# The last key block of causal attention in a bank of its own, joined by VectorE, and weight casts moved to ScalarE

**Trace summary.** The page is one execution under the profiler, slowest core; times in us unless marked ns, Lnnn a source line. Parts: engine busy times, 40 slices in busy tenths (PEclk is TensorE's granted clock), DMA queues, the critical chain, the costliest instruction groups (busy, mean ns, idle before and its releaser), DMA issues.

```text
span 491.8 us, 8887 instructions
## 1 busy us (share of the span) xinstructions
PE 477.9 (97%) x3000; PEld 429.4 (87%) x3000; DVE 377.2 (77%) x971; ACT 302.4 (62%) x706; POOL 276.6 (56%) x369
## 2 busy tenths in 40 slices
PE   8999999999999999999999999999999999999993
PEld 7888988899888888888999999999999999899982
DVE  2775767785885498988878878878878896667896
ACT  2386436436645667765766766766776776655664
POOL 1344324313656556468786786786786797421363
PEclk9999999999999999999999999999999999999999
DMA  9912000020222003766755656756647646000002
GB/s 285 370 42 87 1 0 1 0 87 1 73 80 75 12 0 100 216 182 169 205 142 169 203 143 169 202 141 170 200 133 184 193 126 175 1 1 1 1 1 85
DMA packets 55629, 54.47 MB, mean 111 GB/s; under 512 B 3745, under 2 KB 50465, under 8 KB 55585
## 3 DMA queue, kind: packets, MB, share of 16 engines
q1 hardware_dynamic: 54496, 52.86, 37.4%
q10 hardware_dynamic: 1088, 1.05, 0.6%
HBM read 34.37 MB, written 19.53 MB: 110 GB/s over the span
## 4 chain that ended last, share of the span: by engine, by line
PE 81%; DVE 7%; ACT 4%; DMA 3%; issue 2%; POOL 1%; SPq 1%; ACTq 0%; DVEq 0%; POOLq 0%
PE bank L458 12%; PE bank L459 12%; PE bank L867 5%; PE bank L760 5%; PE bank L452 4%; PE bank L834 4%; PE bank L454 4%; PE bank L453 4%; PE bank L795 3%; PE bank L796 3%; PE bank L797 3%; PE bank L874 3%; PE bank L666 2%; PE bank L668 2%; PE bank L672 2%; PE bank L642 2%
## 5 line engine op out<-in xcount | busy, mean ns | idle before, releaser
L1141 ACT ACTIVATE PR<-SM,nmax 128x128 f32<-128x128 f32 (+3 forms) x128 | 72.1, 563 | 59.4 <-DVE nmax L1748 58.5
L1363 POOL TENSOR_TENSOR PT_lo<-MV,PT_hi 128x512 fp32r<-128x512 f32 (+1 forms) x96 | 84.8, 918 | 40.7 <-ACT PT_hi L1152 40.7
L1748 DVE CUSTOM_DVE_ANT_0 SM<-bank,causal 128x384 f32<-128x384 f32 (+3 forms) x102 | 54.2, 531 | 15.2 <-PE bank L797 12.6
L1307 POOL TENSOR_TENSOR E_lo<-E,E_hi 128x512 fp32r<-128x512 f32 x24 | 31.1, 1296 | 57.7 <-ACT E_hi L1051 57.3
L458 PE MATMUL bank<-XT_hi,W_hi 128*128 128x512 f32 x128 | 52.3, 409 | 1.0 <-ACT XT_hi L1015 0.9
L1767 DVE STREAM_TRANSPOSE BT<-PR 128x128 f32<-128x128 f32 (+1 forms) x100 | 48.2, 499 | 5.3 <-POOL PR L1347 3.3
L459 PE MATMUL bank<-XT_hi,W_lo 128*128 128x512 f32 x128 | 50.3, 393 | 0.0
L1152 ACT CAST PT_hi<-MV 128x512 fp32r<-128x512 f32 (+1 forms) x100 | 40.1, 451 | 0.8 <-DMA MV<-turned_dram 0.8
L760 PE MATMUL bank<-XT_lo,W_hi 128*128 128x512 f32 x128 | 39.8, 392 | 0.0
L1165 ACT ACTIVATE Z_hi<-bank,bias 128x512 fp32r<-128x512 f32 x31 | 21.4, 689 | 29.2 <-PE bank L834 29.1
L458 PE MATMUL bank<-PT_hi,V_hi 128*128 128x128 f32 (+3 forms) x130 | 38.5, 308 | 0.0
(11 more groups left out here) (210 smaller groups left out, 1538.1 us busy)
## 6 DMA issues: line engine op xcount, KB each, us to landing
MV<-turned_dram SPq DMA_DIRECT2D x100, 160.0 KB, 3.3
turned_dram<-BT SPq DMA_DIRECT2D x25, 384.0 KB, 2.9
stage<-pack SPq DMA_DIRECT2D x32, 256.0 KB, 4.2
turned_dram<-BT SPq DMA_DIRECT2D x25, 256.0 KB, 2.7
ln_dram<-Wq_sb SPq DMA_DIRECT2D x4, 512.0 KB, 2.6
Wk_sb<-ln_dram SPq DMA_DIRECT2D x16, 128.0 KB, 2.9
X<-x SPq DMA_DIRECT2D x2, 512.0 KB, 8.6
wraw<-wupT SPq DMA_DIRECT2D x1, 1024.0 KB, 10.0
```

The costliest lines, as they stand in the source:

```text
L1141: act.activation(PR[:, c, 0:(c + 1) * P], SM[:, c % 2, 0:(c + 1) * P], ACT.Exp, bias=nmax1[:, c:c + 1], scale=-1.0, accum_out=sum1[:, c:c ...
L1363: pool.tensor_tensor(by_quad(PT_lo[w % 2], c), moved_part(w, c), by_quad(PT_hi[w % 2], c), ALU.subtract).then_inc(mv_lo, 1)
L1748: dve.tensor_tensor_reduce(SM[:, c % 2, 0:n], s_bank(w, c)[:, 0:n], mask, 1.0, HIGHEST, ALU.add, ALU.min, nmax1[:, c:c + 1]).then_inc(s_ma ...
```

**Old kernel.**

| what | value |
|---|---|
| median of 3 runs (lowest to highest) | 493.93 us (493.33 to 494.09) |
| the profiled execution: its own time, its span | 493.55 us, 491.8 us |
| TensorE matmuls busy | 477.9 us, 97% |
| VectorE busy | 377.2 us, 77% |
| ScalarE busy | 302.4 us, 62% |
| GpSimd busy | 276.6 us, 56% |
| from 250 us to 285 us: TensorE, VectorE, ScalarE, GpSimd busy | 35.00, 28.85, 24.52, 26.01 us of 35.00 |
| waits of TensorE from 215 us to 410 us | one, 1.0 us (for GpSimd's PT_lo) |

**Task.**

```python
def _L1_attn_ref(x, W_Q, W_K, W_V, W_O, b_Q, b_K, b_V, b_O):
    q = jnp.einsum('bpd,hde->bphe', x, W_Q) + b_Q
    k = jnp.einsum('bpd,hde->bphe', x, W_K) + b_K
    v = jnp.einsum('bpd,hde->bphe', x, W_V) + b_V
    scores = jnp.einsum('bqhe,bkhe->bhqk', q, k) / ATTN_SCALE
    S = x.shape[1]
    causal = jnp.tril(jnp.ones((S, S), bool))
    scores = jnp.where(causal, scores, IGNORE)
    attn = jax.nn.softmax(scores, axis=-1)
    z = jnp.einsum('bkhe,bhqk->bqhe', v, attn)
    out = jnp.einsum('bqhe,hed->bqd', z, W_O) + b_O
    return out

x = x + _L0_attn_ref(_layernorm(x, axis=-1), ...)
x = x + _L0_ffn_ref(_layernorm(x, axis=-1), ...)
x = x + _L1_attn_ref(_layernorm(x, axis=-1), ...)
x = x + _L1_ffn_ref(_layernorm(x, axis=-1), ...)
```

**Change tried.** In windows 5 to 21 (17 of 32) the last key block of `attend` no longer goes to bank 6. Its high and low probabilities, now neighbours in one tile PT, are multiplied by the high part of V in one matmul of 256 columns into the unused second half of bank 3, and a 128-column matmul with the low part of V is added to the first of these halves. VectorE then sums the two halves into ZX in SBUF (step E, a reduction over pairs) and adds ZX to the last 128 columns of bank 6. ScalarE's Z_hi waits for that, and TensorE's next scores in bank 3 wait for the first of the two. Besides, for all pairs but the first ScalarE makes the three casts of the weights (steps G in its list), which VectorE did for six of the seven; GpSimd's and VectorE's subtractions wait for those casts.

```diff
@@ -160,12 +160,14 @@
 
         K_parts = sb("K_parts", [P, 2, 2, SEQ], F32R)
         K_hi, K_lo = K_parts[:, :, 0, :], K_parts[:, :, 1, :]
-        PT_hi = [sb(f"PT_hi{i}", [P, CT, SEQ], F32R) for i in range(2)]
-        PT_lo = [sb(f"PT_lo{i}", [P, CT, SEQ], F32R) for i in range(2)]
+        PT = [sb(f"PT{i}", [P, 2, CT, SEQ], F32R) for i in range(2)]
+        PT_hi = [PT[i][:, 0, :, :] for i in range(2)]
+        PT_lo = [PT[i][:, 1, :, :] for i in range(2)]
         SM = sb("SM", [P, 2, SEQ])
         SB = sb("SB", [P, P])
         PR = sb("PR", [P, CT, SEQ])
-        spacer("before_stationary", PHASES - MOVING_PHASE)
+        ZX = sb("ZX", [P, P])
+        spacer("before_stationary", 2 * PHASES - MOVING_PHASE - 4 * P)
         Q_hi = sb("Q_hi", [P, 2, SEQ], F32R)
         Q_lo = sb("Q_lo", [P, 2, SEQ], F32R)
         V_hi = sb("V_hi", [P, V_GROUPS * CT, 2 * DH], F32R)
@@ -242,6 +244,7 @@
         moved = [sem(f"moved{i}") for i in range(2)]
         mv_hi, mv_lo = sem("mv_hi"), sem("mv_lo")
         z_psum, z_hi, z_free = sem("z_psum"), sem("z_hi"), sem("z_free")
+        z_side, z_joined = sem("z_side"), sem("z_joined")
         o_psum, o_free = sem("o_psum"), sem("o_free")
 
         q_absmax, q_scale, q_inv, q_clip, q_round = (
@@ -265,9 +268,9 @@
         STEADY_PE = (steps("S0 Q0 S1 S2 O0 K1 S3 V2 B0"),
                      steps("S0 Q0 S1 S2 O0 K1 S3 V2 B0"))
         STEADY_ACT = (steps("S0 C3 C2 Q0 S1 C1 C0 S2 K1 S3 V2 B0"),
-                      steps("S0 C3 C2 Q0 S1 C1 C0 S2 K1 S3 V2 B0"))
-        STEADY_DVE = (steps("U2 S0 U3 Z0 W2 S1 Q0 S2 O0 G0 G1 G2 G3 R0 S3 K1 U0 U1 R1"),
-                      steps("U2 S0 U3 Z0 W2 S1 Q0 S2 O0 G0 G1 G3 R0 S3 K1 G2 U0 U1 R1"))
+                      steps("S0 C3 C2 Q0 S1 C1 C0 S2 G0 K1 G1 S3 V2 G2 B0"))
+        STEADY_DVE = (steps("U2 E0 S0 U3 Z0 W2 S1 Q0 S2 O0 R0 S3 K1 U0 U1 R1"),
+                      steps("U2 E0 S0 U3 Z0 W2 S1 Q0 S2 O0 G0 G3 R0 S3 K1 U0 U1 R1"))
         EVEN_PE = steps("T0 T1 S0 O0 T2 T3 S1 Q0 S2 O1 K1 A0 S3 V2")
         EVEN_ACT = steps("T0 T1 W2 S0 T2 T3 S1 Q0 S2 K1 A0 S3")
         EVEN_DVE = steps("T0 T1 S0 W2 O0 T2 T3 S1 Q0 S2 O1 R0 K1 S3 A0 R1")
@@ -302,7 +305,7 @@
             2: steps("S0 S1 U2 Q0 S2 U3 K1 S3 R0 V2 M1 M0 R1 U0 U1"),
             1: steps("U2 S0 U3 S1 Q0 S2 K1 S3 R0 R1 V2 U0 U1 B0"),
             0: steps("T0 T1 S0 S1 Q0 T2 T3 S2 K1 S3 R0 G0 R1 V2 U0 U1"),
-            LAST_MOVED: steps("U2 S0 U3 Z0 W2 S1 Q0 S2 O0 R0 S3 K1 R1"),
+            LAST_MOVED: steps("U2 E0 S0 U3 Z0 W2 S1 Q0 S2 O0 R0 S3 K1 R1"),
             WINDOWS - 6: steps("S0 Z0 W2 T0 T1 O0 S1 G3 T2 Q0 S2 T3 R0 K1 B0 S3 R1 A0"),
             WINDOWS - 5: EVEN_DVE,
             WINDOWS - 4: steps("T0 T1 S0 W2 O0 T2 T3 S1 L0 Q0 S2 O1 L1 R0 K1 S3 A0 R1 L2"),
@@ -335,11 +338,11 @@
 
         def cast_by_act(p):
 
-            return p == 1
+            return p >= 1
 
         def casts_before(p, part):
 
-            return 3 * p + part - (3 if p > 1 else 0)
+            return 3 * (p - 1 if cast_by_act(p) else p) + part
 
         def lows_by_dve(w):
 
@@ -360,6 +363,14 @@
         def t_bank(w, c):
 
             return bank[(6 if w == 0 else 4) + c % 2]
+
+        def last_block_aside(w):
+
+            return FIRST_MOVED + 4 <= w < LAST_MOVED - 3
+
+        def joined_windows(w):
+
+            return sum(last_block_aside(v) for v in range(w))
 
         def by_dma(w):
 
@@ -780,6 +791,8 @@
                     pe.wait_ge(pj_lo, 3 * w + 2)
                 if w == 0 and c == 2:
                     pe.wait_ge(prod_done, FFN_STEPS)
+                if c == 1 and last_block_aside(w - 3):
+                    pe.wait_ge(z_side, joined_windows(w - 2))
                 if w > 0:
                     pe.wait_ge(s_max, 4 * w + c - (3 if four_banks(w) else 1))
                 n = (c + 1) * P
@@ -821,7 +834,8 @@
                 pe.wait_ge(z_free, w + 1)
                 if h == 0:
                     pe.wait_ge(pj_lo, 6 * (g + 1))
-                for j in range(CT):
+                aside = last_block_aside(w)
+                for j in range(CT - aside):
                     v = (slice(None), CT * (g % V_GROUPS) + j, slice(h * DH, (h + 1) * DH))
                     high_mm(pe, bank[6][:, j * P:SEQ], V_hi[v], V_lo[v], PT_hi[w % 2][:, j, j * P:SEQ], j == 0,
                             share=True)
@@ -829,10 +843,17 @@
                     pe.wait_ge(mv_lo, CT * moved_windows(w + 1))
                 else:
                     pe.wait_ge(t_free, turns(w + 1))
-                for j in range(CT):
+                for j in range(CT - aside):
                     v = (slice(None), CT * (g % V_GROUPS) + j, slice(h * DH, (h + 1) * DH))
                     mm = pe.matmul(bank[6][:, j * P:SEQ], V_hi[v], PT_lo[w % 2][:, j, j * P:SEQ], start=False,
-                                   stop=(j == CT - 1), skip_group_check=True)
+                                   stop=(j == CT - aside - 1), skip_group_check=True)
+                if aside:
+                    pe.wait_ge(s_max, 4 * (w + 2) + 2)
+                    v = (slice(None), CT * (g % V_GROUPS) + CT - 1, slice(h * DH, (h + 1) * DH))
+                    pe.matmul(bank[3][:, 2 * P:4 * P].rearrange("p (a k) -> p a k", a=2), V_hi[v],
+                              PT[w % 2][:, :, CT - 1, (CT - 1) * P:SEQ], start=True, stop=False, skip_group_check=True)
+                    mm = pe.matmul(bank[3][:, 2 * P:3 * P], V_lo[v], PT_hi[w % 2][:, CT - 1, (CT - 1) * P:SEQ],
+                                   start=False, stop=True, skip_group_check=True)
                 mm.then_inc(z_psum, 1)
 
             def attend_half(r):
@@ -1162,6 +1183,8 @@
                 p, b, h = place(w)
                 g = w // 2
                 act.wait_ge(z_psum, w + 1)
+                if last_block_aside(w):
+                    act.wait_ge(z_joined, joined_windows(w + 1))
                 act.activation(Z_hi[g % 2][:, h, :], bank[6][:], ACT.Identity, bias=bias1[:, p, 4 + h:5 + h],
                                scale=1.0).then_inc(z_hi, 1)
 
@@ -1238,7 +1261,7 @@
                         z_high(w)
                     elif kind == "C":
                         moved_hi(w - 1, c)
-                    elif kind == "G":
+                    elif kind == "G" and (loads_k(w) or w == 0):
                         cast_weights(k_pair(w), c)
                     elif kind == "A":
                         z_high_half(c)
@@ -1313,7 +1336,7 @@
             def split_a(p, i):
 
                 if cast_by_act(p):
-                    pool.wait_ge(wa_act, i + 1)
+                    pool.wait_ge(wa_act, casts_before(p, i) + 1)
                 else:
                     pool.wait_ge(wa_hi, casts_before(p, i) + 1)
                 pool.tensor_tensor(W_lo[p % 2][:, i, :, :].rearrange("p k e -> p (k e)"),
@@ -1369,13 +1392,13 @@
                     moved_low(w - 1)
                 if loads_k(w):
                     split_a(PAIR_OF[(w + 3) // 2], 1)
-                    if cast_by_act(PAIR_OF[(w + 3) // 2]):
+                    if w == FIRST_MOVED:
                         split_a(PAIR_OF[(w + 3) // 2], 2)
                 normalise(w + 1, 0)
                 normalise(w + 1, 1)
                 if loads_o(w):
                     split_b(loads_o(w))
-                if loads_k(w) and not cast_by_act(PAIR_OF[(w + 3) // 2]):
+                if loads_k(w) and w > FIRST_MOVED:
                     split_a(PAIR_OF[(w + 3) // 2], 2)
                 if w == WINDOWS - 4:
                     rstd(6)
@@ -1655,7 +1678,7 @@
                 dve.wait_ge(ld_pack[part], 16 * p + 16)
                 if part == 0:
                     if cast_by_act(p):
-                        dve.wait_ge(wa_act, 1)
+                        dve.wait_ge(wa_act, casts_before(p, 0) + 1)
                     else:
                         dve.tensor_scalar(high, raw, -QSCALE, None, ALU.mult).then_inc(wa_hi, 1)
                         dve.wait_ge(wa_hi, casts_before(p, 0) + 1)
@@ -1773,6 +1796,18 @@
                 dve.tensor_tensor(by_quad(PT_lo[w % 2], c), moved_part(w, c), by_quad(PT_hi[w % 2], c),
                                   ALU.subtract).then_inc(mv_lo, 1)
 
+            def join_last_block(w):
+
+                if not last_block_aside(w):
+                    return
+                dve.wait_ge(z_psum, w + 1)
+                if joined_windows(w):
+                    dve.wait_ge(z_joined, joined_windows(w))
+                dve.tensor_reduce(ZX[:], bank[3][:, 2 * P:4 * P].rearrange("p (a k) -> p k a", a=2), AX.X,
+                                  ALU.add).then_inc(z_side, 1)
+                dve.wait_ge(z_side, joined_windows(w + 1))
+                dve.tensor_tensor(bank[6][:, 3 * P:4 * P], bank[6][:, 3 * P:4 * P], ZX[:], ALU.add).then_inc(z_joined, 1)
+
             def z_low(w):
                 p, b, h = place(w)
                 g = w // 2
@@ -1907,6 +1942,8 @@
                         z_low(w - 1)
                     elif kind == "Z":
```

(2 more changed lines are left out.)

**Outcome.** The kernel needs nearly the same time, 0.22% more.

| | before | after |
|---|---|---|
| median of 9 runs (lowest to highest) | 493.44 us (492.48 to 494.09) | 494.65 us (493.7 to 495.21) |
| span of the profiled execution | 491.8 us | 492.8 us |
| TensorE busy, 230 us to 400 us | 169.95 of 170.00 us | 168.85 of 170.00 us |
| VectorE busy, same stretch | 143.00 us | 147.19 us |
| ScalarE busy, same stretch | 118.05 us | 121.84 us |

The ratio is 1.0022, with a 95% interval of 1.0013 to 1.0031: slower, by about 1.1 us (the medians differ by 1.2 us). The interval lies wholly above 1, but the 0.2% set above is only just passed. TensorE, which had next to no gap in this stretch, now has some. Its granted clock in the stretch is 1.00 of full speed in both profiles, so the clock does not make the difference.

A forecast was written before the change was run, and what follows sets the result against it. TensorE, busy throughout 250 to 285 us, was taken to set the end in the changed heads; -1.9 us gain + 1.8 us waits = -0.1 us, put at 493.5 us since waits may be shorter; range 491.7 to 495.4 us.

The forecast's parts named there:

- the 0.2% set above: Band counted as no change in the whole kernel's time; the prediction gave a result within it a chance of 0.40.
- The gain: On TensorE, three 128-wide matmuls become one of 256 and one of 128: 0.11 us saved per head, 1.9 us over 17.
- The cost of the join on VectorE: VectorE's reduction of 256 columns plus its 128-wide addition: 0.6 us per head, free in most heads, where VectorE waits for TensorE.
- The place of the loss: After heads that load weights, VectorE has no gap and TensorE's K projection would wait: four heads, 1.8 us given back.
- TensorE's wait per such window: TensorE, arriving 0.1 us earlier, would wait about 0.45 us after each head that loads weights, in four heads.
- a slack of 0.57 us: From the end of VectorE's V_lo subtraction, 272.78 us, to the start of the K projection needing its bank, 273.35 us.
- its case for the other side: Delays a quarter larger than the sum and each restart costing more: 495.3 us; slower had a chance of 0.24.
- The sum: The whole kernel's gain and price together: -1.9 + 1.8 = -0.1 us.
- The delay of V_lo: After a weight load, 0.6 us for the join plus 0.3 us for GpSimd's weight split waiting on ScalarE's cast.
- the casts taken from VectorE do not help: VectorE's saved casts bring no gain, since it then waits for GpSimd.

**Why the prediction of no change was wrong: the place was right, the wait too small.**

The main cause of the measured outcome: in four windows (a window is the work of one head, about 9.3 us), each behind one that loads weights, VectorE's join of the block set aside comes on a VectorE that has no gap, and TensorE loses about 0.76 us there (its windows took 9.89 to 9.94 us where others took 9.16 us, 3.03 us in all), more than the shorter product saves in all 17 heads. With just these four heads left as before, the rest of the change makes the kernel faster: ratio 0.9962 (0.9948 to 0.9977) against 1.0022 (1.0013 to 1.0031) for the whole.

- **The gain**, one 128-wide matmul less per head, was forecast at 0.11 us per head, 1.9 us in all. Right: undisturbed windows went from 9.27 us to 9.16 us. By the rows of before, the step after a 128-wide matmul is 0.06 us in one place and 0.12 us in the next; the window's length shows the whole cost. The Trainium skill, in "TensorE: Matmul & The Clock Gate", section "Back-to-back issue gap", says that in a stream of weight loads and matmuls both set the spacing, which at 128 columns is above the time of the columns alone. The trace agrees in that the matmul less saved 0.11 us, more than the step of 0.06 us.
- **The cost of the join on VectorE**, forecast at 0.6 us, took 0.63 us (270.58 to 271.21 us). In windows without a load it cost no time, as forecast: VectorE waited 0.58 us for TensorE ahead of it, and where its V_lo came later by the join, it still ended 0.62 us ahead of the K projection (263.37 and 263.99 us).
- **The place of the loss**, the four windows after a load, where V_lo's subtraction frees the bank of the K projection, was forecast and found: the waits of TensorE's matmuls from 230 us to 400 us are four, all for V_lo.
- **The term that was mis-sized is TensorE's wait per such window: 0.45 us forecast, 0.78 us lost in the window looked at.** The forecast was 0.9 us of delay of V_lo, less a slack of 0.57 us, plus 0.1 us by which TensorE comes earlier. V_lo did end 0.90 us later (273.68 us instead of 272.78 us). But TensorE came 0.20 us earlier and not 0.1 us, as the product with V is shorter both in the window that loads and in the window after it: with no wait the K projection would have started at 273.15 us (267.45 us plus the 5.70 us of the undisturbed window, 258.29 to 263.99 us) instead of 273.35 us. And the forecast let TensorE go on at the moment V_lo ends, at full pace. The K projection began 0.15 us after that end, at 273.83 us, and its first step took 0.30 us instead of 0.23 us. So the loss is 0.33 us (0.90 less 0.57) + 0.20 + 0.15 + 0.07 = 0.75 us, and 0.03 us more are spread over the window. The mean of the four windows is 0.76 us, and -1.9 + 4 x 0.76 = +1.1 us, the measured difference. The prediction had a cost of restarts only in its case for the other side.
- On the pause of 0.15 us the Trainium skill, in "Perfetto Trace Analysis", section "Per-engine timelines", says that the profiled end of a VectorE instruction comes before its semaphore has reached the other engines. The trace agrees in that the gap is there; how it divides between the semaphore and the weight load behind it isn't shown. The pause is not the same everywhere: the score matmul that waited for VectorE's reduction began 0.05 us after its end (270.97 and 271.02 us).
- **Saying less than the sum was wrong.** The sum was 0.1 us below before, 493.8 us, and the prediction said 493.5 us, since the waits may come out shorter. A slack of 0.57 us read between an end and a start is shorter by what it takes to hand over, so such an estimate errs towards too small a wait.
- **The delay of V_lo came out partly by luck.** Its 0.9 us were 0.6 us for the join and 0.3 us for a later weight split on GpSimd, put on ScalarE's longer list of casts. The split was 0.44 us later, and mostly for another reason: with only the casts moved it was 0.10 us, and with only the join it was 0.36 us, as the join in the loading window delays VectorE and ScalarE, and the weight cast with them, whichever engine makes it. What brought the 0.44 us back to 0.26 us at VectorE was not forecast either: GpSimd's normalisation behind the split became 0.18 us shorter (0.41 us instead of 0.59 us).
- **That the casts taken from VectorE do not help** was right for the casts alone and not quite beside the join. With only the casts moved the kernel took 492.95 us against 493.23 us before (ratio 0.9995, 0.9982 to 1.0008). With the join alone, the casts kept on VectorE, it took 495.44 us (ratio 1.0045, 1.0032 to 1.0058), more than with both. Counted from the start of the product with V behind the load, the move of the casts lets V_lo end 0.09 us earlier without the join (5.13 instead of 5.22 us), where that only lengthens an unused slack, and 0.10 us earlier with it (6.23 instead of 6.33 us), where TensorE waits for it: the four windows took 39.67 us together instead of 40.08 us.

**What to carry to other kernels.**

When work moves from an engine that sets the time to one that has room on average, look for the windows in which that engine has no room, and count them: here 4 of 17 turned a gain into a loss, and leaving those four out kept it. Read the slack of a wait from the end of the one to the start of the other, and take off the hand-over and the slow first step, here about 0.2 us. Take off as well all that the waiting engine has saved on its way there, here another 0.2 us. An engine that comes late because it waited for a third one has no room, whatever its busy share says.

**What the runs showed of the hardware that was not expected.**

A matmul that started after such a wait of TensorE was followed late, in all four windows: the 256-wide step behind the first hole took 0.22 to 0.23 us instead of 0.11 us, and the 512-wide one behind the second 0.30 to 0.31 us instead of 0.23 us. And GpSimd's 128x128 normalisation behind the weight split took 0.58 to 0.60 us in the three kernels in which VectorE then cast weights (before, with only the join, and with only the new addresses), but 0.40 to 0.41 us in the three in which ScalarE did. The kernels with only the new addresses and with only the casts moved differ in nothing but the move of the casts, so the move makes the difference. VectorE's cast ran beside the normalisation (268.10 to 268.51 us and 268.18 to 268.77 us before); that it is this cast that slows it was not tested by itself.
